# Routing of each sequence inside the attention of the sequence two later, and expert data loaded before the attention ends

## The edit

The routing of sequence e (layernorm, turn, split, logits, top 8, turned weights) moves from the expert stage into the attention of sequence e+2, between its items, with PSUM bank 4 and the last two buffers of probabilities as its room. The split tokens and the weights of each sequence are written to memory. At the end of the attention the first weights of the experts, the split tokens of the first four sequences and the first routing rows are loaded into the room of the context, which is dead by then. The end of the last sequence (division, projection, layernorm, residual) and the routing of the last two sequences are worked off in the first 24 of the experts' 96 steps, which are unrolled. The raw expert weights now have one buffer in place of two. `n` below is an item of the attention, or an expert step.

```diff
+def project_out(pe, w, ps, e, i):          # as before, but usable from both stages; so are head_sums,
+    ...                                     # head_outputs, delta_stats, delta_norm, delta_rstd, residual
+def route_stats(dve, w, e):
+    dve.wait_ge(w["x1_step"], e * 3 + 3)
+    ...
+    for n in range(ST):
+        dve.bn_stats(w["r_st"][:, n, :], w["dl"][:, n, :]).then_inc(w["r_stats"], 1)
+    ...
+def route_norm(dve, w, e, xn):
+    dve.wait_ge(w["r_rstd"], 2 * e + 2)
+    ...
+        ins = dve.tensor_scalar(xn[:, n, :], w["dl"][:, n, :], w["r_mv"][:, n, 0:1], w["r_rs"][:, n:n + 1],
+                                ALU.subtract, ALU.mult)
+    ins.then_inc(w["r_xn"], 1)
+def route_turn(pe, w, ps, e, i, xn):
+    pe.wait_ge(w["r_xn"], e + 1)
+    ...
+            mm = pe.transpose(bank_of(ps, i)[:, c:c + P], xn[:, n, kt * P:(kt + 1) * P], w["eye"][:, :])
+def route_high(act, w, ps, e, i, hi_part, whole):
+    act.wait_ge(w["r_turned"], e + 1)
+    turned = bank_of(ps, i).rearrange("p (k s) -> p k s", k=KT)
+    act.copy(hi_part, turned).then_inc(w["r_high"], 1)
+    act.copy(whole, turned).then_inc(w["r_high"], 1)
+def route_low(dve, w, ps, e, i, hi_part, lo_part):
+    dve.wait_ge(w["r_high"], 2 * e + 2)
+    dve.tensor_tensor(lo_part, bank_of(ps, i).rearrange("p (k s) -> p k s", k=KT), hi_part, ALU.subtract).then_inc(w["r_low"], 1)
+def route_logits(pe, w, ps, e, i, whole):
+    pe.wait_ge(w["r_low"], e + 1)
+    for n in range(ST):
+        for kt in range(KT):
+            mm = pe.matmul(bank_of(ps, i)[:, n * E:(n + 1) * E], whole[:, kt, n * P:(n + 1) * P], w["rw"][:, kt, :],
+                           start=(kt == 0), stop=(kt == KT - 1))
+    mm.then_inc(w["r_logits"], 1)
+def route_top(dve, w, call, m):              # route_keep, route_shift, route_exp: copy, subtract the largest, exp
+    dve.wait_ge(w["r_exp"], call + 1)
+    ...                                      # max, match_replace, sum, subtract, reciprocal, scale
+def route_select(pe, w, ps, call, i, m):
+    pe.wait_ge(w["top_step"], 9 * call + 9)
+    ...                                      # m transposes
+def route_weights(act, w, ps, call, i, m, wT):
+    act.wait_ge(w["r_sel"], call + 1)
+    ...
+    act.copy(wT[:, 0:m * P], bank_of(ps, i, m * P)[0:E, :]).then_inc(w["wT_copied"], 1)
 # attention, SyncE
                     stack_queries(b)
+                    if b >= 2:
+                        write_routed(b - 2)
                     write_keys(b, 1)
+                    if b >= 2:
+                        write_weights(b - 2)
 ...
-                sp.wait_ge(x1_out, 16 * B)
+                sp.wait_ge(kc_done, B * NT)
+                sp.wait_ge(key_ready, B * 8)
+                expert_weights(sp, a, w["raw"], 0, w["raw_in"])
+                sp.wait_ge(w["r_out"], 32 * (B - 2))
+                for e in range(B // 2):
+                    for i in range(PARTS):
+                        sp.dma_start(w["xnT"][i][0][:, :, e * S:(e + 1) * S].bitcast(F32), xr_dram[i, e]).then_inc(w["xr_in"], 16)
+                sp.wait_ge(w["wT_out"], 16 * (B - 2))
+                routing_rows(sp, w["wb0"], wT_dram, 0, w["wb_in"][0])
 # attention, TensorE
+                        if b >= 2:
+                            if n == 7:
+                                pe.wait_ge(ot_copied[0], b)
+                                route_turn(pe, w, ps, b - 2, 4, w["r_norm"])
+                            if n == 12:
+                                pe.wait_ge(w["rw_in"], 16)
+                                route_logits(pe, w, ps, b - 2, 4, w["r_whole"])
+                            if n == 21:
+                                pe.wait_ge(w["r_kept"], b - 1)
+                                route_select(pe, w, ps, b - 2, 4, ST)
 ...
-                project_out(B - 1)
 # attention, ScalarE: route_high at n == 8, route_exp at 15, route_weights at 22
 # attention, VectorE
+                        if b >= 2:
+                            if n == 0:
+                                route_stats(dve, w, b - 2)
+                            if n == 3:
+                                route_norm(dve, w, b - 2, w["r_norm"])
+                            if n == 9:
+                                route_low(dve, w, ps, b - 2, 4, w["r_parts"][0][:, :, :].bitcast(F32), w["r_parts"][1][:, :, :])
+                            if n == 14:
+                                route_keep(dve, w, ps, b - 2, 4, 0, b - 2)
+                                route_shift(dve, w, b - 2, b - 2, ST)
+                            if n == 17:
+                                route_top(dve, w, b - 2, ST)
 ...
-                for step in range(2):
-                    head_sums(B - 1, 1, step)
-                for step in range(RPIECES + 1):
-                    head_outputs(B - 1, 1, step)
-                delta_stats(B - 1)
-                delta_norm(B - 1)
+                head_sums(dve, w, ps, B - 1, 1, 0)
 # experts, SyncE: f1 and f2 first, then in the loop over groups
+                def group(done, n_raw, n_rows, p):
+                    sp.wait_ge(wlo_done, 3 * done + 3)
+                    expert_weights(sp, a, raw, n_raw, raw_in)
+                    ...
+                    routing_rows(sp, wb[1 - p], wT_dram, n_rows, wb_in[1 - p])
+                        if done == 0:
+                            ...                # split tokens of sequences 4 and 5, x1 of the first seven
+                        if done == 3:
+                            sp.wait_ge(w["x1_out"], 16 * B)
+                            ...                # x1 of the last sequence
+                            sp.wait_ge(w["wT_copied"], B - 1)
+                            sp.dma_start(wT_dram[E:2 * E, 2 * S:4 * S], wT[:, :]).then_inc(w["wT_out"], 16)
+                            sp.wait_ge(w["wT_out"], 16 * (B - 1))
 # experts, TensorE, called after step n of the first 24
+                def seam(n):
+                    if n == 3:
+                        route_turn(pe, w, ps, B - 2, SIDE, xn)
+                    if n == 5:
+                        route_logits(pe, w, ps, B - 2, SIDE, whole)
+                    if n == 7:
+                        pe.wait_ge(w["r_kept"], B - 1)
+                        project_out(pe, w, ps, B - 1, SIDE)
+                    if n == 16:
+                        pe.wait_ge(w["delta_read"], B)
+                        route_turn(pe, w, ps, B - 1, SIDE, xn)
+                    if n == 18:
+                        route_logits(pe, w, ps, B - 1, SIDE, whole)
+                    if n == 22:
+                        pe.wait_ge(w["r_kept"], B)
+                        route_select(pe, w, ps, B - 2, SIDE, 2 * ST)
 # the other engines' parts of the same steps are placed likewise: VectorE at n = 0 to 9, 13, 14, 17, 19, 21,
 # ScalarE at 4, 17, 20, 23, GpSimd at 0, 8, 10 to 13. The first step has no down product of zeros.
```

More of the change, by code:

```diff
@@ L117, in load_turned, with bank_of, head_sums @@
         sp.dma_start(w["ctxT_raw"][:, kt, :], a["ctxT"][b, kt * P:(kt + 1) * P, :]).then_inc(w["ctxT_in"], 16)
+def bank_of(ps, i, n=BANK):
+    return ps[:, i * BANK:i * BANK + n]
+def head_sums(dve, w, ps, b, half, step):
+    if step == 0:
+        dve.wait_ge(w["probs_used"], b * UNITS + (half + 1) * UH)
+        dve.tensor_copy(w["ot"][:, :], bank_of(ps, 4 + half)).then_inc(w["ot_copied"][half], 1)
+    else:
+        dve.wait_ge(w["ot_copied"][half], b + 1)
+        dve.sem_inc(w["passed"], 1)
+        dve.stream_shuffle(w["wsum"][:, :], w["ot"][:, :], [HD] * 32).then_inc(w["ot_step"][half], 1)
@@ new lines, in head_outputs @@
+def head_outputs(dve, w, b, half, step):
+    before = b * (RPIECES + 1) + 1
+    if step < RPIECES:
+        piece = w["wsum"][:, step * RCOLS:(step + 1) * RCOLS]
+        if step == 0:
+            dve.wait_ge(w["ot_step"][half], before)
+        dve.reciprocal(piece, piece).then_inc(w["ot_step"][half], 1)
+    else:
+        dve.wait_ge(w["ot_step"][half], before + RPIECES)
+        dve.scalar_tensor_tensor(out=w["on"][half][:, :], in0=w["ot"][:, :], scalar=RENORM, in1=w["wsum"][:, :],
+                                 op0=ALU.mult, op1=ALU.mult).then_inc(w["on_ready"][half], 1)
@@ new lines, in project_out, with delta_stats @@
+def project_out(pe, w, ps, e, i):
+    pe.wait_ge(w["on_ready"][0], e + 1)
+    pe.wait_ge(w["on_ready"][1], e + 1)
+    for n in range(ST):
+        for g in range(H // GH):
+            mm = pe.matmul(bank_of(ps, i)[:, n * D:(n + 1) * D],
+                           w["on"][g // 2][:, (g % 2) * S + n * P:(g % 2) * S + (n + 1) * P],
+                           w["wo0"][:, g, :], start=(g == 0), stop=(g == H // GH - 1))
+    mm.then_inc(w["delta_ready"], 1)
+def delta_stats(dve, w, ps, e, i):
+    dl, st_d, mv_d = w["dl"], w["st_d"], w["mv_d"]
+    dve.wait_ge(w["delta_ready"], e + 1)
+    if e > 0:
+        dve.wait_ge(w["x1_out"], 16 * e)
+        dve.wait_ge(w["r_xn"], e)
+    dve.scalar_tensor_tensor(out=dl[:, :, :], in0=bank_of(ps, i).rearrange("p (n d) -> p n d", n=ST),
```

(183 more changed lines are left out.)

582 lines of the change are left out of this document (250 added, 332 removed).

## What the kernel has to compute

```python
# x: 8 sequences x 256 tokens x 256; context: 8 x 1601 x 256; 16 heads of 16
x = x + tanh(g_xattn[0]) * softmax_attention(layernorm(x), ctx, mask)   # scores clipped to +-50, out projection,
                                                                        # times residual scale, layernorm, gamma, beta
# mixture of 32 experts, 8 kept per token
h = layernorm(x)
probs = softmax(h @ router_w.T)
rw, sel = top_k(probs, 8); rw = rw / sum(rw)
for e in range(32):
    w_e = sum(where(sel == e, rw, 0))
    acc += (silu(h @ w_gate[e]) * (h @ w_up[e])) @ w_down[e] * w_e[:, None]      # 256 -> 96 -> 256
x = x + tanh(g_ffn[0]) * acc
x = x + tanh(g_xattn[1]) * linear_attention(layernorm(x), ctx)          # its context sums are formed in the first stage
x = x + tanh(g_ffn[1]) * quantised_feed_forward(layernorm(x))
```

## Baseline

| what | value |
|---|---|
| median of 3 runs | 1526.48 us |
| the profiled execution | 1526.22 us, span 1524.5 us |
| TensorE busy over the span | 1364.4 us (89%) |
| mean granted TensorE clock | 0.948 |
| TensorE clock, 820 to 840 / 840 to 860 / 860 to 880 / 880 to 900 / 900 to 920 us | 0.82 / 0.50 / 0.50 / 0.56 / 1.00 |
| TensorE busy in the same five stretches of 20 us | 8.07 / 3.57 / 17.24 / 10.94 / 18.10 us |
| the cast to the high part of a 128x768 weight tile, ScalarE | 0.87 us |
| the low part of the same tile, GpSimd | 1.83 us |
| one expert step in the steady state (24 matmuls) | 4.24 us (1130.21 to 1134.45 us) |
| TensorE's wait for the first weighted product of the experts | 1.5 us |

### Its profile

How to read it: one execution, slowest core, us unless ns; L and a number is a source line. 1 busy time by engine, 2 the same in 40 slices (tenths; PEclk the granted TensorE clock), 3 DMA queues, 4 the chain that set the end, 5 groups by cost and what they waited for, 6 DMA issues and landing times. The chain is left out here.

```text
span 1524.5 us, 25895 instructions
## 1 busy us (share of the span) xinstructions
PE 1364.4 (89%) x9850; PEld 973.8 (64%) x9850; DVE 996.9 (65%) x1781; ACT 834.9 (55%) x1168; POOL 516.2 (34%) x550
## 2 busy tenths in 40 slices
PE   3999999999999999999997569999989999776774
PEld 3747648467485574664853558888878888655552
DVE  4487695885966958769667544444455556559985
ACT  3494783955937739469385223334323333248875
POOL 1031121211321213022200325555535545427765
PEclk9999999999999999999999579999999999998875
DMA  7845908639268185491740553434324352200000
GB/s 216 285 158 181 321 11 288 216 87 316 107 206 303 30 291 189 121 341 48 231 184 1 174 152 96 121 96 121 96 70 124 82 135 72 82 2 8 8 14 28
DMA packets 113284, 213.89 MB, mean 140 GB/s; under 512 B 43736, under 2 KB 82656, under 8 KB 111136
## 3 DMA queue, kind: packets, MB, share of 16 engines
q1 hardware_dynamic: 112256, 209.92, 43.7%
q0 software_dynamic: 928, 2.62, 0.6%
HBM read 147.20 MB, written 65.31 MB: 139 GB/s over the span
## 5 line engine op out<-in xcount | busy, mean ns | idle before, releaser
L572 ACT ACTIVATE probs<-ps 128x1024 f32<-128x1024 f32 (+1 forms) x416 | 413.9, 1028 | 32.9 <-PE ps L464 32.9
L719 DVE TENSOR_SCALAR probs<-probs,prob_max 128x1024 f32<-128x1024 f32 (+1 forms) x416 | 336.0, 821 | 69.7 <-ACT probs L572 64.0
L479 PE MATMUL ps<-probs,vaug 128*32 128x256 f32 (+1 forms) x3328 | 264.2, 391 | 8.9 <-DVE probs L719 8.6
L1196 DVE TENSOR_TENSOR hu<-sg,wb 128x512 f32<-128x512 f32 x96 | 99.3, 1035 | 203.7 <-ACT sg L1069 195.1
L464 PEld LDWEIGHTS ps<-qstk,kstk 64*128 64x128 f32 (+1 forms) x1664 | 120.1, 180 | 165.1 <-ACT probs L572 116.1
L464 PE MATMUL ps<-qstk,kstk 64*128 64x256 f32 (+1 forms) x1664 | 205.4, 326 | 2.5 <-ACT probs L572 2.5
L1241 POOL TENSOR_TENSOR h_lo<-hw,h_hi 128x512 fp32r<-128x512 f32 x96 | 125.6, 1309 | 223.5 <-ACT h_hi L1071 223.5
L1071 ACT CAST h_hi<-hw 128x512 fp32r<-128x512 f32 x96 | 59.6, 621 | 199.9 <-DVE hw L1200 199.9
L540 ACT ACTIVATE ek<-ps 128x256 f32<-128x256 f32 (+1 forms) x104 | 39.9, 384 | 161.6 <-PE ps L384 161.6
L987 PE MATMUL ps<-whi_d,h_hi 128*128 128x256 f32 x392 | 111.9, 286 | 6.2 <-POOL h_lo L1241 6.2
L479 PEld LDWEIGHTS ps<-probs,vaug 128*32 128x32 f32 (+1 forms) x3328 | 66.3, 108 | 72.1 <-DVE probs L719 21.9
(11 more groups left out here) (231 smaller groups left out, 2811.3 us busy)
## 6 DMA issues: line engine op xcount, KB each, us to landing
kstk<-kparts SPq DMA_DIRECT2D x16, 3202.0 KB, 12.3
kparts<-kpart SPq DMA_DIRECT2D x64, 400.5 KB, 5.5
kparts<-kpart SPq DMA_DIRECT2D x64, 400.0 KB, 5.9
wb<-wT_rows SPq DMA_DIRECT2D x34, 384.0 KB, 5.1
ctxT_raw<-ctxT SPq DMA_DIRECT2D x16, 800.5 KB, 8.1
ctx<-ctx SPq DMA_DIRECT2D x8, 1536.0 KB
wb<-wT_rows SPq DMA_DIRECT2D x34, 256.0 KB, 4.7
qstk<-qparts SPq DMA_DIRECT2D x16, 512.0 KB, 4.8
```

The lines of the kernel that those rows point to most:

```text
L479: mm = pe.matmul(ps[32 * j:32 * j + 32, c:c + S], vaug[0:n, t, h * VW:h * VW + 32], probs[0:n, u % PROBS, COL[j]:COL[j] + S], start=(t == ...
L572: act.activation(probs[0:n, u % PROBS, :], ps[0:n, c:c + 2 * BANK], ACT.Exp).then_inc(exp_done, 1)
L719: dve.tensor_scalar(probs[0:n, u % PROBS, :], probs[0:n, u % PROBS, :], PROB_MIN, w["prob_max"][0:n, c:c + 1], ALU.max, ALU.min).then_inc( ...
L1196: dve.tensor_tensor(hu[:, :], sg[:, s % 2, :], wb[p][:, s // 2, (s % 2) * BLK:(s % 2 + 1) * BLK], ALU.mult).then_inc(weighted, 1)
```

## Timing with the edit

New time over old: 0.9756, so faster.

The changed kernel took 1489.93 us (median of 4 runs, 1486.96 to 1491.8) against 1527.12 us for the kernel before on the same chip (1525.27 to 1527.89): a ratio of 0.9756, 95% interval 0.9737 to 0.9776, or 37.2 us. The two profiled executions have spans of 1487.0 and 1524.5 us. The mean granted clock of TensorE rose from 0.948 to 0.964.

A forecast was written before the change was run, and what follows sets the result against it. TensorE sets the pace on both sides of the 70 us between attention and experts, and nothing sets it between them. 64.5 - 9.6 - 8.7 - 6 - 8 = 32 us gained, so 1494 us, 1484 to 1506 in 8 of 10 cases.

The forecast's parts named there:

- the main cause: Between last attention and first expert matmul: experts begin once first weights are split, near 831 us, 61.6 us earlier.
- The clock, a rival that falls: Hole between attention and experts: theory B, gain is the granted clock; holding it up gains at least 20 us; no chance given.
- The first expert step: Start of the experts: the down step on zeros (1.4 us) and the first weighted product's wait (1.5 us) go.
- The price inside the attention: Six attention sequences: 9.6 us of added TensorE work, and 6 us of stall before the output projection.
- The stall: Six attention sequences: VectorE gets about 1.8 us more ahead of the projection's sums; 1 us of stall each, 6 us.
- The price between the expert steps: Between expert steps: 8.7 us for two sequences and the projection, 8 us for late weights, held-up loads and vector work.
- weights issued behind a wait of SyncE: Expert steps: late weights of the second group and loads held up behind the last routing, within an 8 us allowance.
- The slower outcome: In-order waits stall every attention sequence over 5 us, first 24 expert steps about 1 us more each; about 1535 us; chance 0.02.

## Looking back

### Why the prediction was right, and which of its terms were off

The prediction was 1494 us, a gain of 32 us, and 1489.93 us were measured, a gain of 37.2 us. The direction and the main cause were right.

**The main cause, right.** The kernel gains because the chain between the last attention matmul and the first expert matmul (division, projection, layernorm, store and load, routing, each waiting for the one before) is gone from TensorE's path: 70.1 us before, 8.1 us after. The forecast was a start of the experts 61.6 us earlier, from three casts on ScalarE and three subtractions on GpSimd behind the last attention matmul, about 8 us; measured 62.0 us and 8.09 us. Two runs show that it takes both the work between the expert steps and the early loads. With the work of the last two sequences done ahead of the first expert step, all loads still early, the first expert matmul came 34.3 us later, and the kernel took 1509.6 us. With only the loads put back to the start of the expert block it took 1503.78 us, TensorE waiting 14.3 us for the split tokens. The third part, the routing of the first six sequences inside the attention, stood in both of these runs; no run takes it out alone.

**The clock, a rival that falls.** In the kernel before TensorE ran at 1.2 GHz for 64.8 us around the hole, so the gain could have been the clock. With filler matmuls put into TensorE's waits, which held the clock of the kernel before at 1.00 all through the hole but for 3.4 us, the hole shrank only from 70.1 to 61.3 us and the kernel took 1522.05 us, 5.8 us less than the kernel before. The Trainium skill, page "TensorE: Matmul & The Clock Gate", section "Part 1: The HAM clock gate", says that the low clock is the default and that activity releases it; the trace agrees, with 10.2 us at 0.50 around the hole of 8.1 us in the changed kernel, and full clock after that for 218 us.

**The first expert step, nearly right.** The change leaves out the first step's down products on zeros and should end a wait for the first weighted product (VectorE's last product of an expert step, one for each of 96 steps). 2.9 us were taken for the two; the stretch from the first expert matmul to the first weighted product fell by 3.7 us (8.99 to 5.31 us).

**The price inside the attention, near in sum and wrong in one part.** The routing matmuls moved into the attention were forecast to cost 15.6 us: 1.6 us of matmuls in each of six sequences, and 1 us of stall in each ahead of the output projection. Measured were 14.7 us up to the last attention matmul, 13.9 us of them in the six sequences, the other 0.7 us there before any routing begins. In one sequence, matmul by matmul, the parts were 1.8 us of matmuls (0.65 transposes, 0.9 logits, 0.22 selection) and 0.4 us of stall. The stall was not where it was forecast: the wait of TensorE for the input of the projection was 0.2 us at the most, as before. It came earlier in the sequence, at a PSUM bank that VectorE freed later: the statistics of the routed sequence, 0.72 and 0.25 us, stand ahead of that operation on VectorE, which is busy 4.87 of 5 us at this place of a sequence. The step that was mis-sized is the stall, 1 us forecast and 0.4 us measured.

**The price between the expert steps, forecast too high by 3 us.** For the work of the last two sequences laid between the first 24 expert steps 16.7 us were taken, 8.7 us of matmuls and 8 us of waits. Measured were 13.4 us (from weighted product 0 to 26, 110.06 us before and 123.51 us after), and with this work left out the same stretch took 109.97 us and the kernel 1474.63 us. By the starts of the matmuls behind them, the added matmuls cost 6.0 us (transposes 0.36 and logits 0.81 for each of two sequences, projection 3.26, selection 0.35) and not 8.7: the projection had been charged with its 5.51 us in the kernel before, and part of that stretch ran at 1.2 GHz. The waits are then 7.5 us. Three can be named. 2.5 us are for weights issued behind a wait of SyncE, which had been forecast as a kind; a run with that order reversed took them away (step 26 fell from 7.61 to 5.08 us), though its median of 1489.57 us was not lower, at a lower clock in most of its executions. 1.0 us is a normalisation on VectorE stretched by GpSimd, told further below. And 1.8 us lie at step 21, which had not been thought of. There ScalarE loads the table of exp for one small exponential and then the table of silu again:
```profile
945.15 1.28 ACT L295 ACT_TABLE_LOAD   x1
946.44 0.31 ACT L295 ACTIVATE pr<-pr 128x128 f32<-128x128 f32 x1
946.77 1.28 ACT L1222 ACT_TABLE_LOAD   x1
948.07 0.60 ACT L1222 ACTIVATE sg<-ps 128x512 f32<-128x512 f32 x1
```
2.92 us pass from the first load to the next silu, and TensorE comes to wait for the product behind it:
```profile
950.17 0.73 PE L1122 MATMUL ps<-xnT,whi_u 128*128 128x512 f32 x2 [1.01 <-DVE hw L1312]
...
952.19 0.39 PE L1122 MATMUL ps<-whi_d,h_hi 128*128 128x256 f32 x1 [0.36 <-POOL h_lo L1371]
```
Told by TensorE's own steps, from the first down matmul of one to that of the next, this one took 6.03 us (946.16 to 952.19 us), where a step without added work mostly takes 4.2 to 4.3 us in both kernels. (VectorE's products alternate between short and long intervals, so one of them, 6.37 us against 3.38 us before, overstates the share.) Neither the exponential nor the normalisation was moved in any run, so these two shares are read from the trace and not shown by an experiment. Of the other 2.2 us, 0.6 us is TensorE's wait for the input of the selection; the rest is spread over the steps.

**The sum.** 62.0 + 3.7 - 14.7 - 13.4 = 37.6 us against 32 us forecast. Of the 5.4 us between the two sums (32.2 us unrounded), 3.3 us are the price between the steps, 0.9 us the price inside the attention, 1.2 us the start of the experts. The slower outcome that the prediction priced, about 1535 us, was added up too low: stalls of 5 us in place of 1 us in six sequences and 1 us more in each of 24 steps are 48 us on top of 1494 us, about 1542 us.

### What to carry to other kernels

A stage that begins with a chain over several engines and transfers (normalise, turn, route, write, read back) is worth hiding part by part in stages that TensorE fills: here 62 us of hole went for 28 us of longer stages, and it needed both the work and its loads moved. What is hidden is paid at the full-clock duration of its own matmuls plus the in-order waits that it brings (6.0 and 7.5 us between the expert steps, 1.8 and 0.4 us in a sequence of the attention); so price a moved matmul from a stretch at full clock, and look for a table switch or a load that is issued behind a wait. Ask of a half clock in a hole what it holds up: if the hole is a chain of other engines, holding the clock up gives back only a small part of it, here 8.8 of 70.1 us.

### What the runs showed of the hardware that was not expected

- The clock fell though TensorE had been busy most of the time. In the kernel before with fillers 128 columns wide it was busy 18.47 and then 16.38 of 20 us, with weight loads busy for 15.43 and 15.82 us, and the clock fell at 860.5 us for 20.5 us. With fillers 512 columns wide it was busy 17.50 of 20 us in the second of those stretches, with weight loads busy for 8.83 us, and the clock held to 878.0 us. But that run also has one more filler ahead of the transposes of two blocks, and in the last 5 us before 860.5 us TensorE was busy 3.96 us in it and 3.00 us in the other. So whether the width or something else made the clock fall is not shown.
- VectorE's small operations stretch while GpSimd works. Normalising one sequence took 3.23 us between expert steps, where GpSimd ran two subtractions without a break. The products behind it, with GpSimd idle from 920.03 to 922.23 us, took their usual 0.68 and 0.69 us, and so did the product at 914.37 us, whose second input is in PSUM, while GpSimd was at work. VectorE:
```profile
914.37 0.69 DVE L1312 TENSOR_TENSOR hw<-hu,ps 128x512 f32<-128x512 f32 x1
916.96 3.23 DVE L240 TENSOR_SCALAR e_xn<-dl,r_mv,r_rs 128x256 f32<-128x256 f32 x2 [1.90 <-POOL r_rs L232]
920.10 0.68 DVE L1308 TENSOR_TENSOR hu<-sg,wb 128x512 f32<-128x512 f32 x1
920.82 0.69 DVE L1312 TENSOR_TENSOR hw<-hu,ps 128x512 f32<-128x512 f32 x1
```
and GpSimd at the same time:
```profile
913.56 2.36 POOL L1353 TENSOR_TENSOR wlo_g<-raw_g,whi_g 128x768 fp32r<-128x768 f32 x1
...
916.90 1.28 POOL L1371 TENSOR_TENSOR h_lo<-hw,h_hi 128x512 fp32r<-128x512 f32 x1
918.14 1.89 POOL L1353 TENSOR_TENSOR wlo_u<-raw_u,whi_u 128x768 fp32r<-128x768 f32 x1
```
  The same normalisation took 0.74 us in the run with this work ahead of the steps, where GpSimd was idle. Told by TensorE's own steps, the one in which it falls took 5.24 us (918.33 to 923.57 us) instead of 4.24 us; by the weighted products, steps 14 and 15 together took 9.93 us, and 8.48 us before. The Trainium skill, page "SBUF — State Buffer", section "Who interferes with whom", says that the two engines share one pair of ports, and that an operation that needs it and comes second waits for the whole instruction of the other; the trace agrees, since VectorE's end at 920.19 us falls behind GpSimd's at 920.03 us.
- A table load of ScalarE is 1.28 us, and 1.29 to 1.30 us lie between its start and the next operation. The Trainium skill, page "ScalarE: Activation LUTs", section "What ACT_TABLE_LOAD costs", gives 1283 ns for the load, which agrees, and about 2.66 us for every switch with its drain; here two switches and the exponential between them took 2.92 us together, so the measurement decides for 1.3 us each.
